# First and last pass of a two-layer adapted FFN reordered on TensorE and VectorE, one piece of W1 in plain fp32

**Profiler page.** One profiled execution on the slowest core, in us unless ns is written; L12 is line 12 of the kernel. 1 busy time (PEld: TensorE's weight loads), 2 busy tenths in 40 slices (PEclk: granted clock), 3 DMA queues, 4 the chain that ended last, 5 costly groups with the idle time before them and its releaser, 6 DMA issues.

```text
span 92.2 us, 1709 instructions
## 1 busy us (share of the span) xinstructions
PE 86.2 (94%) x588; PEld 82.1 (89%) x588; DVE 55.5 (60%) x195; ACT 32.7 (35%) x93; POOL 23.1 (25%) x47
## 2 busy tenths in 40 slices
PE   5997999999999999989999999999999999998950
PEld 5966999998999999968999999999999899997830
DVE  0044998226558904087599288669558689552980
ACT  5266859646135423231151321223140423222010
POOL 7993003999530043122000201200200200000000
PEclk9999999999999999999999999999999999999999
DMA  2999999833410399300008320030003030000035
GB/s 44 363 325 355 391 403 359 262 114 98 138 49 0 110 287 199 71 4 4 0 0 208 140 82 32 0 114 0 0 0 121 0 114 0 4 0 0 0 132 209
DMA packets 7018, 10.90 MB, mean 118 GB/s; under 512 B 738, under 2 KB 4322, under 8 KB 7010
## 3 DMA queue, kind: packets, MB, share of 16 engines
q1 hardware_dynamic: 7010, 10.80, 36.3%
HBM read 7.70 MB, written 2.10 MB: 106 GB/s over the span
## 4 chain that ended last, share of the span: by engine, by line
PE 76%; DVE 10%; DMA 6%; issue 1%; ACT 1%; SPq 1%; DVEq 0%
PE acc L362 45%; PE layer L443 10%; DMA cat_w_n<-in_cat_w_dram 6%; PE layer L362 4%; PE bank_x_u L362 3%; PE layer L395 3%; PE layer L354 2%; PE bank_x_u L354 2%; PE layer L453 2%; PE acc L507 1%; DVE gated L854 1%; PE bank_x_u L403 1%; PE bank_gated L354 1%; PE bank_gated L395 1%; PE acc L513 1%
## 5 line engine op out<-in xcount | busy, mean ns | idle before, releaser
L362 PE MATMUL acc<-m_b,x_t 128*128 128x408 f32 x84 | 17.9, 356 | 0.0
L362 PEld LDWEIGHTS acc<-m_b,x_t 128*128 128x128 f32 x84 | 15.1, 188 | 0.0
L362 PE MATMUL acc<-cat_w_s 128*128 128x256 f32 (+1 forms) x84 | 13.8, 315 | 0.5 <-DVE cat_w_s L775 0.5
L362 PEld LDWEIGHTS acc<-cat_w_s 128*128 128x128 f32 x84 | 12.4, 188 | 1.3 <-DVE cat_w_s L775 1.3
L362 PE MATMUL acc<-m_a,x_t 128*128 128x256 f32 x84 | 12.3, 285 | 0.0
L362 PEld LDWEIGHTS acc<-m_a,x_t 128*128 128x128 f32 x84 | 11.2, 191 | 0.1
L309 POOL CAST m_b<-lora_g 128x64 fp32r<-128x64 f32 x8 | 2.6, 329 | 30.9 <-PE acc L362 30.9
L443 PE MATMUL layer<-m,x_t 128*128 128x168 f32 x64 | 10.3, 306 | 0.0
L775 DVE TENSOR_TENSOR cat_w_s<-cat_w_n,cat_w_s 128x512 fp32r<-128x512 f32 (+3 forms) x8 | 5.8, 760 | 6.6 <-ACT cat_w_s L643 6.6
L443 PEld LDWEIGHTS layer<-m,x_t 128*128 128x128 f32 x64 | 9.4, 189 | 0.0
L643 ACT ACTIVATE x_t<-x_f 128x512 fp32r<-128x512 f32 x8 | 5.1, 632 | 8.4 <-DVE x_f L823 8.2
(11 more groups left out here) (104 smaller groups left out, 147.2 us busy)
## 6 DMA issues: line engine op xcount, KB each, us to landing
x_t<-in_x_turned_dram SPq DMA_DIRECT2D x4, 512.0 KB, 4.5
cat_w_n<-in_cat_w_dram SPq DMA_DIRECT2D x4, 452.0 KB, 4.7
out_dram<-y SPq DMA_DIRECT2D x7, 256.0 KB, 2.0
w_cat_n<-in_w_cat_dram SPq DMA_DIRECT2D x4, 340.5 KB, 7.4
g_stack<-g SPq DMA_DIRECT2D x3, 196.0 KB, 4.7
cat_w_n<-in_cat_w_dram SPq DMA_DIRECT2D x1, 512.0 KB, 8.5
lora_a_g<-in_lora_a_dram SPq DMA_DIRECT2D x8, 64.0 KB, 2.0
exp_b_n<-in_exp_b_dram SPq DMA_DIRECT2D x1, 512.0 KB, 7.7
```

What stands on the lines that cost most here:

```text
L362: last = pe.matmul(dst, left[a], right[b], start=start and n == 0, stop=stop and n == 2, skip_group_check=True)
```

**Old kernel.**

| | us |
|---|---|
| median of 3 runs | 94.32 (94.08 to 94.83) |
| profiled execution, its own time | 94.15 |
| its span in the trace | 92.2 |
| TensorE busy | 86.2 (94%) |
| weight loads busy | 82.1 (89%) |
| VectorE busy | 55.5 (60%) |
| ScalarE busy | 32.7 (35%) |
| GpSimd busy | 23.1 (25%) |

**Task.**

```python
def layer0(x):                                   # labels itok_B_0_4
    h = x @ weight.T + bias + 0.5 * (x @ lora_A[label]) @ lora_B.T
    logits = h @ route_w.T                       # 8 experts, top 1, gate = its logit
    return x + sum_e gate[e] * (h @ A[e].T) @ Bw[e].T
def layer1(x):                                   # labels itok_B_0_15
    h = x @ W + (x @ lora_A[label]) @ lora_B[label]
    p = softmax(h @ W_router.T)                  # top 2 of 8, renormalised: combine
    return x + h @ W_base.T + b_base + 2 * sum_e combine[e] * (h @ A_stack[e].T) @ B_stack[e].T
out = layer1(layer0(x))
```

**Change tried.** A third piece of W1, the 256 columns of chunk 2, is multiplied in plain fp32 as the two of chunk 0 are. The rest of W1 is split in two pieces on ScalarE and VectorE. In the first and the last pass TensorE's calls come in another order; on VectorE route1 falls into rank1 and gate1, and low_u1, route0, sum_y and the two parts of route1 come in another order there.

```diff
@@ -186,6 +186,8 @@
         M1_LOW_AT = ((3, 1), (4, 2), (5, 6), (7, 8))
         W1_LOW_ALL = 2 * KC
 
+        EXACT = ((0, 1), (0, 0), (2, 1))
+
         FIRST = 2
 
         WARM = 8
@@ -406,17 +408,16 @@
 
             def multiply_first_w1(k):
 
-                if k == 0:
-
-
-                    pe.wait_ge(cat1_w1_in[0], 16)
-                    for n, (a, b) in reversed(tuple(enumerate(BLOCKS))):
+                for piece, n in enumerate((1, 0)):
+                    if (k, n) in EXACT:
+
+                        a, b = BLOCKS[n]
+                        pe.wait_ge(cat1_w1_in[k], 16)
                         for c in range(FIRST):
                             at = NCAT + c * P
-                            pe.matmul(banks[BANK_OF[F_M1[c][n]]][:, 0:b - a], cat1_w1_n[:, 0, at:at + P],
-                                      cat1_w1_n[:, 0, a:b], start=True, stop=False, skip_group_check=True)
-                    return
-                for piece, n in enumerate((1, 0)):
+                            pe.matmul(banks[BANK_OF[F_M1[c][n]]][:, 0:b - a], cat1_w1_n[:, k, at:at + P],
+                                      cat1_w1_n[:, k, a:b], start=k == 0, stop=False, skip_group_check=True)
+                        continue
                     pe.wait_ge(cat1_w1_low, 2 * (k - 1) + piece + 1)
                     for c in range(FIRST):
                         multiply_w1(c, n, range(k, k + 1))
@@ -559,6 +560,7 @@
             multiply_lora_b1(1)
             pe.wait_ge(exp_b0_low, 1)
             ffn0(0)
+            pe.wait_ge(cat1_w1_low, W1_LOW_ALL + 1)
             multiply_w1(3, 0)
 
             pe.wait_ge(*low_of(F_G1 + 1))
@@ -594,15 +596,29 @@
                 adapt0(q, 0)
                 adapt0(q, 1)
                 side1(p, 1, range(KC) if p > 0 else range(KC - 1, KC))
-                turn_gated1(p, 0)
-                base1(p, 0, late if p > 0 else range(KC))
-                turn_u1(p, 1)
-                turn_gated0(q, 0)
-                turn_gated0(q, 1)
-                adapt_base1(p, 0)
-                ffn1(p, 0)
-                adapt_side1(p, 1)
-                if q < PAIRS - 1:
+                if p > 0:
+                    turn_gated1(p, 0)
+                    base1(p, 0, late)
+                    turn_u1(p, 1)
+                    turn_gated0(q, 0)
+                    turn_gated0(q, 1)
+                    adapt_base1(p, 0)
+                    ffn1(p, 0)
+                    adapt_side1(p, 1)
+                else:
+                    base1(p, 0, range(KC))
+                    turn_gated1(p, 0)
+                    turn_u1(p, 1)
+                    adapt_base1(p, 0)
+                    base1(p, 1, early)
+                    adapt_side1(p, 1)
+                    turn_gated0(q, 0)
+                    turn_gated0(q, 1)
+                    ffn1(p, 0)
+                if p == 0:
+                    ffn0(q)
+                    base1(p, 1, late)
+                elif q < PAIRS - 1:
                     base1(p, 1, early)
                     ffn0(q)
                     base1(p, 1, late)
@@ -622,15 +638,16 @@
             side1(p, 1, late)
             base1(p, 0, early)
             turn_u1(p, 1)
-            base1(p, 0, late)
+            base1(p, 0, range(KC // 2, KC - 1))
+            adapt_side1(p, 1)
+            base1(p, 0, range(KC - 1, KC))
             adapt_base1(p, 0)
             turn_gated1(p, 0)
-            adapt_side1(p, 1)
             base1(p, 1, early)
             ffn1(p, 0)
+            turn_gated1(p, 1)
             base1(p, 1, late)
             adapt_base1(p, 1)
-            turn_gated1(p, 1)
             ffn1(p, 1)
 
 
@@ -701,7 +718,8 @@
             for k in range(KC):
                 pack_w0(k)
             act.wait_ge(w1_rest_in, 16)
-            copy(cat1_w1_s[HIGH][:, :, NFIRST:NW], cat1_w1_n[:, :, NFIRST:NW]).then_inc(cat1_w1_high, 1)
+            for a in range(NFIRST, NW, P):
+                copy(cat1_w1_s[HIGH][:, :, a:a + P], cat1_w1_n[:, :, a:a + P]).then_inc(cat1_w1_high, 1)
             high_m1(0, 1)
             high_m1(1, 1)
             high_m1(0, 0)
@@ -834,7 +852,7 @@
                 at = U1_AT[side]
                 low(u1[:, side, :, U1 - 1], acc_of(2 * p + side)[:, at:at + R1], u1[:, side, :, 0]).then_inc(u1_low, 1)
 
-            def route1(p, side):
+            def rank1(p, side):
                 t = 2 * p + side
                 at = SIDE_AT[side]
                 scores = acc_of(2 * p + side)[:, at + ER:at + SIDE]
@@ -846,6 +864,9 @@
                 finished(dve.scalar_tensor_tensor(out=chosen[:, side, :], in0=expert_no[:, :], scalar=top1_at[:, side, 1:2],
                                                   in1=first[:, side, :], op0=ALU.is_equal, op1=ALU.add))
 
+            def gate1(p, side):
+                t = 2 * p + side
+                at = SIDE_AT[side]
                 dve.wait_ge(expo_ready, t + 1)
                 finished(dve.scalar_tensor_tensor(out=weight[:, side, :], in0=chosen[:, side, :], scalar=1.0,
                                                   in1=expo[:, side, :], op0=ALU.mult, op1=ALU.mult,
@@ -856,6 +877,10 @@
                                          scalar=inverse[:, side:side + 1],
                                          in1=weight[:, side, :].unsqueeze(2).to_broadcast([P, E, RE]),
                                          op0=ALU.mult, op1=ALU.mult).then_inc(gated1_ready, 1)
+
+            def route1(p, side):
+                rank1(p, side)
+                gate1(p, side)
 
             def low_gated1(p, side):
                 dve.wait_ge(gated1t_high, 2 * p + side + 1)
@@ -897,7 +922,8 @@
             sum_m1(1, 1)
             sum_m1(0, 0)
             sum_m1(1, 0)
-            low_w1(2 * KC - 1, slice(0, KC), NFIRST, NW)
+            for n, a in enumerate(range(NFIRST, NW, P)):
+                low_w1(2 * KC - 1 + n, slice(0, KC), a, a + P)
             dve.wait_ge(*high_of(F_M0_LAST))
             dve.tensor_copy(m0[1][:, :, 0:SIDE], m0[0][:, :, 0:SIDE]).then_inc(m0_copied, 1)
             sum_m1(2, 0)
@@ -930,9 +956,14 @@
                     low_gated1(p - 1, 1)
                     sum_y(p - 1, 1)
                 route1(p, 0)
-                route0(q, 0)
-                route0(q, 1)
-                low_u1(p, 1)
+                if p == 0:
+                    low_u1(p, 1)
+                    route0(q, 0)
+                    route0(q, 1)
+                else:
+                    route0(q, 0)
+                    route0(q, 1)
+                    low_u1(p, 1)
                 low_gated1(p, 0)
                 low_gated0(q, 0)
                 low_gated0(q, 1)
@@ -945,14 +976,17 @@
             p = PAIRS - 1
             low_u1(p, 0)
             low_gated1(p - 1, 1)
-            route1(p, 0)
+            rank1(p, 0)
             low_u1(p, 1)
+            gate1(p, 0)
+            sum_y(p - 1, 1)
+            rank1(p, 1)
             low_gated1(p, 0)
-            route1(p, 1)
-            sum_y(p - 1, 1)
+            gate1(p, 1)
             low_gated1(p, 1)
             sum_y(p, 0)
             sum_y(p, 1)
+
 
 
 # ---- launch: one core; inputs and the output as the reference has them ----
```

**Predicted.** TensorE was taken to bound the kernel from about 9 to 88 us. Gains of 0.25 (front), 0.8 (first pass) and 0.45 (last pass) sum to 1.5, less 0.1: 94.32 - 1.4 = 92.9 us, range 92.3 to 93.8.

**After the run.** The edit saved 1.6% of the run time.

The changed kernel took 92.97 us (median of 4 runs, 92.72 to 93.34) against 94.57 us before in the same comparison (94.08 to 95.46): a ratio of 0.984, 95% interval 0.9806 to 0.9874. (The ratios in this text are not quotients of the two medians; these differ by 1.60 us.) The profiled execution took 92.91 us, its span is 90.8 us (92.2 before).

The account below looks back on a forecast made before the run.

Parts of the forecast that it names:

- 0.1 for what was overlooked: Whole kernel: an allowance of 0.1 us taken off the summed gain of 1.5 us.
- TensorE bounds the kernel, so closed gaps are handed on: From about 9 to 88 us: TensorE is 94% busy; the change is worth gaps closed less gaps opened.
- First pass, 1.19 us of waits gone, 0.35 us of a new one in front of ffn0, net 0.8: First pass: weight loads' waits of 0.77 and 0.42 us for VectorE go, ffn0 waits 0.35 us; net 0.8 handed on.
- the forecast gives each order a wait of its own: First pass: with base1 ahead of the transpose and low_u1 ahead of route0, both waits go, 1.19 us.
- Last pass, 0.45 us: Last pass: the 0.47 us wait for low_u1 goes, small new waits open; last output sum, at 89.56, ends 0.45 us earlier.
- the ranking of the last tile starts about as early as VectorE is rid of sum_y: Last pass, VectorE: claimed start of the last tile's ranking; no size of its own within the 0.45 us.
- waits for u1_t and the low part of gated1 that take some back: Last pass: small new waits that take back some of the gain from the closed 0.47 us wait; not sized singly.
- Front, 0.25 us: Kernel start: TensorE's 0.47 us wait for chunk 2's first split piece closes by plain products; 0.25 us gained.

**Why the prediction was right, and where a term was wrong.**

The kernel took 92.97 us; 92.9 was forecast, as 94.32 less 0.25 us in the front, 0.8 in the first pass, 0.45 in the last, and plus 0.1 for what was overlooked. The main cause of the outcome is that in the first and last pass TensorE no longer stands idle for VectorE: in the trace these passes are 0.73 and 0.88 us shorter, and with the two in the new order and the front left as it was the kernel took 92.83 us, 0.9828 of the time before, with the whole change 92.97 us, 0.984. That the forecast came so close is in part luck: the kernel before took 94.57 us in the comparison, not 94.32, and the fall was 1.60 us, not 1.4.

- **TensorE bounds the kernel, so closed gaps are handed on: right for the two passes.** TensorE's busy time did not fall (86.2 and 86.7 us), the span did. What the first pass gained was still there at the last: with the first pass alone in the new order the stretch between the two passes took 33.49 us, before 33.52, and the kernel 93.45 against 94.46 us, 0.9881 (0.9819 to 0.9943).
- **First pass, 1.19 us of waits gone, 0.35 us of a new one in front of ffn0, net 0.8: right.** The trace shows a new wait of 0.28 us and a pass that is 0.73 us shorter (7.45 to 6.72). The waits alone would give 0.91; the 0.18 us between is not traced to a row.
- **Both engines had to be reordered; the forecast gives each order a wait of its own** (base1 ahead of the gate's transpose closes 0.77 us, the low part of u1 ahead of route0 closes 0.42). Neither is worth that by itself. With TensorE's orders alone the kernel was slower, 1.0102 (1.0071 to 1.0133): the 0.77 us for the gate turned into 1.10 us for u1. With VectorE's orders alone it took 1.000 (0.9972 to 1.0028).
- **Last pass, 0.45 us: right mechanism, too small.** It gave 0.88 us (11.21 to 10.33), 0.74 of it at the last output sum; the rest lies behind that sum (2.64 to 2.50 us) and is not traced. The mis-sized step is "the ranking of the last tile starts about as early as VectorE is rid of sum_y", with waits for u1_t and the low part of gated1 that take some back. The sum, of 0.68 us, fills the time in which VectorE waits for the scores anyway: it ended at 83.83 where the ranking began at 83.81 and its scores' product had ended at 83.78. The ranking began 1.57 us earlier than before, of which 0.52 were handed on from ahead. So, besides the 0.47 us for u1, the 0.56 us in front of the last ffn1 went, and most of the 0.31 us for the last gate, for which the forecast has no term; the new waits were 0.22 us each. It took both engines: with VectorE's orders alone the wait in front of the last ffn1 stayed (0.59 us), with TensorE's alone that for the last gate grew to 1.28 us.
- **Front, 0.25 us: not borne out.** With the front alone the kernel took 94.41 against 94.46 us, 0.9991 (0.9958 to 1.0024). The step was that TensorE's wait for the split of chunk 2 (0.47 us by its products, 0.80 by its weight loads) is on the path, and that closing it gains 0.25 us (the forecast's own times, 9.59 and 9.89, would give 0.30). In the trace of before the wait is on the path; but it depends on how early TensorE comes there, and that differs between executions. Of the six traces with chunk 2 still split, three have a wait of 0.73 to 0.90 us where the first plain products, with chunk 0, had taken 1.82 to 1.97 us of weight loads; one has 0.43 us behind 2.39, one (with the first pass alone in the new order) none behind 2.79, and in one a late load had held TensorE up before. In both traces with the plain piece the first products took long (2.54 and 2.61 us), so that little was left to close, and the plain piece costs more work: 0.86 us in the chain of work, where six products of that width take 0.71. The products with W0 began at 12.76 and 12.83 us with the plain piece, and at 12.63 to 12.93 without it, at 14.02 behind the late load. No trace has the plain piece behind fast first products, so a small gain in such executions is not excluded.
- **The sum came out near since two errors cancel**: 0.25 us in the front that did not show, about 0.4 too little in the last pass.

**What to carry to other kernels.**

When two engines, each of which works through its instructions in order, wait for each other, price a reordering on both queues at once: moving work into a wait on one engine can only move the wait to the next thing that the other engine has not yet done, and here either half was worth nothing or less, both together 1.6 us of the span. A wait seen in the first microseconds of one trace need not stand in the next execution, or not in that length (here 0.90 us to none); look for it in several before removing it. An operation on an engine that waits anyway costs nothing if it ends before what is waited for: read when that arrives, not only how long the operation takes.

**What the runs showed of the hardware that was not expected.**

The same first products ran at two speeds, from one execution to another. The 256 wide products with chunk 0 come right behind the eight warming products. Their rows (busy time in us, then the mean duration of one instruction in ns) in the trace of before, and in that of the kernel with the first pass alone in the new order:

```profile
L416 PE MATMUL acc<-cat_w_n 128*128 128x256 f32 x4 | 1.0, 380 | 0.0
```

```profile
L416 PE MATMUL acc<-cat_w_n 128*128 128x256 f32 x4 | 1.9, 628 | 0.0
```

The 392 wide products right behind them took 492 and 498 ns, nearly the same. So only the start differs: the moment from which TensorE is fast lies ahead of these first products in one execution, and behind them in the other. In the other six traces the mean of the 256 wide ones with chunk 0 lies between (380 to 584 ns); in one of them, with TensorE's orders alone, single instructions of these first products took 379 and 634 ns. The granted clock is given as 1.00, its upper level, for the stretch of these products in both traces, so these rows do not name the cause. The Trainium skill says that TensorE starts throttled and that activity releases the throttle (TensorE: Matmul & The Clock Gate, What's actually happening). A release that comes at another moment in each execution would fit these durations, but the clock rows here do not show it.
